# A graph layer's kernel: the edge layer's output kept in HBM by the first pass, the loads of each convolution's last two halves on two queues, and three blocks of semaphore clears taken away

## The chip, the cores and the metric

One Trainium2 chip, one core of it. The metric is the device time of one launch in microseconds; lower is better. An engine's queue (SPq, ACTq, POOLq) issues DMAs, all of which run on the core's 16 DMA engines. "Half" is 512 edges or nodes, "pair" two halves, "tile" 128 rows.

## The reference

50000 nodes and 50000 edges with 96 channels, edges sorted by destination, 4 numbers of edge data. All float32.

```python
node_feat = mlp(x, W_node)                    # mlp: relu(h @ W + b), then batch norm over all rows
edge_feat = mlp(edge_attr, W_edge)
message = mlp(concat([x[src], x[dst], edge_feat]), W_msg)
x = layernorm(x + segment_sum(message, dst) + node_feat)
deg = segment_sum(ones, dst) ; dinv = deg ** -0.5          # with self loops
h = prelu(gcn_conv(x, src, dst, W1, b1), a)
h = prelu(gcn_conv(h, src, dst, W2, b2), a)
out = layernorm(x + h)
```

## The kernel before

The edges are padded to 50176 = 49 pairs = 98 halves = 392 tiles. Five stages follow each other, each a block with its own semaphores.

**First pass** (0 to 80 us). The edge layer is computed for its batch statistics only. For each of 98 halves SP loads the 5 x 512 edge data (`ea`), PE multiplies (L627), ACT writes the relu to one of four buffers `h4` (L746), DVE takes `bn_stats` (L297). Meanwhile POOL already gathers source rows for the message pass. The batch norm of the edge layer is then folded into the weights `w_ef`, so that the message pass needs only the relu.

**Message pass** (to 770 us), 49 pairs. POOL gathers x[src] into `msg`, 8 gathers a pair and 7 pairs ahead (L585), and two tiles of x[dst] a pair, the "near" ones, into `g_dst` (L598), for which it waits until `d_sum[0]` has counted the pair before the last. The other six tiles of x[dst] a pair are not gathered: SP loads the window of x that holds the destinations (`x_win`, L565) and the row of destinations, sent to 96 partitions (`dst_i`, L554), DVE makes 0/1 matrices of it (`hot_x`, L383), and PE multiplies the two (L696). `dst_i` is a single buffer: SP reloads it for the next half when DVE has made its matrices of this one. For each half PE also transposes the source rows (L669), recomputes the edge layer at the even half for both halves (L680, 4 recorded instructions), whose relu ACT writes to `feat` (L783), makes the message products (L655 to L657), transposes the near rows (L691) and runs the node layer (L710). ACT writes the relu of the products to `msg` (L756) and stores it to the table `rows` by the pair (L768). SP's order within a half is: read two or four window starts into registers, `dst_i`, the edge data of two halves (even half only), `xc`, the windows.

**First layer** (811 to 1221 us), **convolution layer 1** (1228 to 1745 us) and **2** (1751 to 2275 us). A convolution gathers 4 tiles of source rows for each of 98 halves (L1171, 784 in both layers), stores them to `rows`, and loads four windows of `rows` (`l_win`, L1203, SP) for each half, one for each tile; DVE makes 0/1 matrices (L1252), PE sums (L1332 to L1354), ACT and DVE finish, and ACT stores `z` or `out`. A half's window loads wait until the rows of the half after it have been stored.

Behind each of the last four stages stands a block of its own in which POOL clears the stage's semaphores (L91) while the other engines wait at its end: 85, 35, 47 and 47 semaphores.

Of the kernel before, what the change touches and what calls it, by code (L numbers as in the profile page):

```python
# [6 lines left out]
C = 96  # L7
# [12 lines left out]
BLOCKS, IN_BLOCK = 7, 14  # L20

# [35 lines left out]
def build_program(nc, n, a, out):  # L57
# [15 lines left out]
    sq_tab = nc.dram_tensor("sq", [chunks, P], F32, kind="Internal").ap()  # L73

    with ExitStack() as ctx:
# [3 lines left out]
        def semaphores(c, prefix=""):  # L79
            held = []  # L80

            def sem(name):
                held.append(c.enter_context(nc.semaphore(prefix + name)))
                return held[-1]

            c.callback(clear, held)
            return sem, lambda name, n=2: [sem(f"{name}_{i}") for i in range(n)]
# [35 lines left out]
        with ExitStack() as c1:  # L123
# [6 lines left out]
            g_far = sb1("g_far", [P, HALF, C])  # L130
            g_cols = sb1("g_cols", [C, 2, COLS])
            feat = sb1("feat", [C + 1, COLS])
            ea = sb1("ea", [P, 2, COLS])
            xc = sb1("xc", [C + 1, 2, COLS])
            h = sb1("h", [C, COLS])
            h4 = [h[:], feat[0:C, :], g_cols[:, 0, :], g_cols[:, 1, :]]
# [8 lines left out]
            dst_i = sb1("dst_i", [XP, COLS], I32)  # L145
            hot_x = sb1("hot_x", [P, XW, COLS])
            node_w = sb1("node_w", [P, XW])
# [33 lines left out]
            mea_in = pair("mea_in", SLOTS); e_layer = pair("e_layer"); feat_set = pair("feat_set")  # L181
# [8 lines left out]
            ps_t, ps_d, ps_e, ps_n, ps_p, ps_s = bank[0], bank[1], bank[2:4], bank[4], bank[5:7], bank[7]  # L190
# [20 lines left out]
            def in_all(s):  # L211

                return (halves - s + 2 * SLOTS - 1) // (2 * SLOTS)

# [38 lines left out]
            def _(dve):  # L253
# [41 lines left out]
                def edge_stats(s, it):  # L295
                    dve.wait_ge(e_relu[s], it + 1)
                    V.bn_stats(st[:, bass.ds(it * (2 * SLOTS) + s, 1), :].rearrange("p a k -> p (a k)"),  # L297
                               h4[s % SLOTS]).then_inc(e_stat[s], 1)
# [15 lines left out]
                step(V.bn_stats(st[:, halves - 1, :], h4[(halves - 1) % SLOTS][:, 0:last_cols]), "e_stats")  # L314
# [59 lines left out]
                def hots(b, i):  # L374

                    q = i % 2
                    if later(b) or i:
                        dve.wait_ge(d_sum[1 - q], nth_of(b, i - 1) if i else b * (IN_BLOCK // 2))
# [8 lines left out]
                def node_stats(b, i):  # L387
                    dve.wait_ge(n_relu[i % 2], nth_of(b, i))
                    V.bn_stats(st[:, bass.ds(b * IN_BLOCK + i, 1), :].rearrange("p a k -> p (a k)"), h[:]).then_inc(n_stat[i % 2], 1)
# [113 lines left out]
            def _(sp):  # L503
# [5 lines left out]
                def edge_stats(s, it):  # L509
# [7 lines left out]
                    if peeled(it) and it == 0 and s == 2 * SLOTS - 1:  # L517
                        for to, of in loads:
                            sp.dma_start(to, of).then_inc(nodes_in, 16)
                prepass(sp, edge_stats)  # L520
                sp.wait_ge(edges_in, 16 * len(end_loads))

                def edge_features(half):

                    s, it = half
                    ats = [it * (SLOTS * COLS) + (s + k) * COLS for k in range(2)]
                    if not peeled(it):
                        ats = [sp.snap(at) for at in ats]
                    for k, at in enumerate(ats):
                        if not there((s + k, it)):  # L530
                            continue
                        if peeled(it) and it == 0:
                            sp.wait_ge(ea_used[s + k], in_all(s + k))
                            sp.wait_ge(ea_used[s + k + SLOTS], in_all(s + k + SLOTS))
                        else:
                            sp.wait_ge(e_layer[k], nth((s + k, it - 1)))
                            if not peeled(it):
                                sp.sem_inc(sp_passed, 1)
                        sp.dma_start(ea[32 * (s + k):32 * (s + k) + 5, 0, :], a["eaT"][:, bass.ds(at, COLS)]).then_inc(mea_in[s + k], 16)
                edge_features((0, 0))  # L540

                def messages(s, it):
# [5 lines left out]
                    if not peeled(it):  # L548
                        at, more = sp.snap(at), sp.snap(more)
                    lows = [sp.value_load(ends_i[0:1, 1, bass.ds(it * (SLOTS * HALF) + s * HALF + u, 1)], min_val=0, max_val=n_pad - 1)  # L550
                            for u in range(near(s), HALF)]
# [3 lines left out]
                    if q == 0:  # L555
                        edge_features(ago(s, it, -2))
# [12 lines left out]
            def _(pool):  # L569
# [3 lines left out]
                for i, one_of in enumerate((ones[:], feat[C:C + 1, :], xc[C:C + 1], msg[:, :, CNT:CNT + 1])):  # L573
# [43 lines left out]
            def _(pe):  # L617
# [21 lines left out]
                def products(half):  # L639
# [5 lines left out]
                    pe.wait_ge(feat_set[q], nth(half))  # L645
# [6 lines left out]
                    for u in range(HALF):  # L652
# [4 lines left out]
                        last = T.matmul(o, feat[:, e], w_ef[:], start=False, stop=True)  # L657
                    last.then_inc(pre[q], 1)

                def messages(s, it):  # L660
# [3 lines left out]
                    if there(here):  # L664
# [9 lines left out]
                        if q == 0:  # L674
                            for k in range(2):
                                pe.wait_ge(mea_in[s + k], it * 16 + 16)
                            if not first:
                                pe.wait_ge(feat_set[1], nth(last_one))
                            for k in range(2):
                                T.matmul(ps_e[k][0:C, :], w_edge[32 * (s + k):32 * (s + k) + 5, :], ea[32 * (s + k):32 * (s + k) + 5, 0, :],  # L680
                                         start=True, stop=True).then_inc(e_layer[k], 1)
# [58 lines left out]
            def _(act):  # L740
                def edge_stats(s, it):
                    act.wait_ge(ea_used[s], it + 1)
                    if later(it) or s >= SLOTS:
                        other = (s + SLOTS) % (2 * SLOTS)
                        act.wait_ge(e_stat[other], it + s // SLOTS)
                    nc.scalar.activation(h4[s % SLOTS], ps_pre[s % SLOTS][0:C, :], ACT.Relu).then_inc(e_relu[s], 1)  # L746
# [24 lines left out]
                def messages(s, it):  # L771
# [5 lines left out]
                    if there(here):  # L777
                        act.wait_ge(turned[q], nth(here))
                        if first:
                            act.wait_ge(steps, when["e_stats"])  # L780
                        nc.scalar.copy(g_cols[:, 0, :], ps_t[0:C, :]).then_inc(src_cols[q], 1)
                        act.wait_ge(e_layer[q], nth(here))
                        nc.scalar.activation(feat[0:C, :], ps_e[q][0:C, :], ACT.Relu).then_inc(feat_set[q], 1)  # L783
                    if there(last_one) and q == 0:
                        store(last_one)
                    if there(here):
# [3 lines left out]
                        nc.scalar.activation(h[:], ps_n[0:C, :], ACT.Relu).then_inc(n_relu[q], 1)  # L790
# [15 lines left out]
        with ExitStack() as c3:  # L806
            z_res = c3.enter_context(nc.sbuf_tensor("z_res", [P, chunks, C], F32))
            with ExitStack() as c2:
                first_layer(nc, maker(c2, "l0_"), *semaphores(c2, "l0_"), c2, groups, chunks, a, rows, area, z_tab[0], x1_tab, bank,
                            iota_f, part_f, lo_i, flag_i, w_node, comb, msx, nsc, z_res, sqs)  # L810
            for layer in (1, 2):
                with ExitStack() as c2:  # L812
                    conv_layer(nc, maker(c2, f"l{layer}_"), *semaphores(c2, f"l{layer}_"), c2, layer, groups, chunks, a, out, rows, area,
                               z_tab[layer - 1], z_tab[1] if layer == 1 else None, x1_tab, sq_tab, bank, iota_i, iota_f, part_f, ident,
                               ends_i, lo_i, pool_sems[layer], flag_i, w2, z_res, sqs, dinv)


def first_edges(nc, lo_i, tile, n, most):
# [668 lines left out]
```

## Time and profile before

| | |
|---|---|
| median of 3 runs | 2284.8 us (2245.1, 2284.8, 2294.73) |
| profiled execution | 2281.55 us, span 2279.7 us |
| busy | PE 87%, PEld 77%, DVE 66%, POOL 60%, ACT 39% |
| mean granted clock of PE | 0.918 |
| DMA | 387.78 MB, 170 GB/s |

The profile is one execution. 1.00 of the granted clock is TensorE's 2.4 GHz, 0.50 is 1.2 GHz; a value between is a mixture. Times in rows are microseconds from the span's start.

### The profile page before, as it was taken

To read this page: it belongs to the slowest core of one execution; us is meant where nothing else is said; L and a number is where in the kernel's file an instruction comes from. 1 tells how busy PE (TensorE), PEld (TensorE's weight loads), DVE (VectorE), ACT (ScalarE), POOL (GpSimd) and SP (SyncE) were. 2 spreads that over 40 slices of the span, in tenths; PEclk is the share of its full clock that TensorE was granted. 3 is DMA by queue.
4 is the path that set the end of the run, shared out by engine and by line. 5 is a ranking of instruction groups with operands and counts; after the bars stand their busy time and mean duration, and the time that the engine had idled before them with its cause. 6 is when DMAs were issued, how large, how long until landed. Compare 5 with 4: busy or idle time off the path is not lost. (4 is left out here: it accounts for less than half of the span.)

```text
span 2279.7 us, 52339 instructions
## 1 busy us (share of the span) xinstructions
PE 1991.5 (87%) x14240; PEld 1752.5 (77%) x14240; DVE 1494.0 (66%) x5739; ACT 894.3 (39%) x2945; POOL 1366.4 (60%) x1485
## 2 busy tenths in 40 slices
PE   8889999999999569999993788888874799998997
PEld 4577787878787458888882778878874799998997
DVE  8734666655656869999993566565664566666665
ACT  6413332322223137777772121121221344444544
POOL 6666777766631013333335777777773777777772
PEclk9969999997889779999996998998997899999999
DMA  2336676655645247777773777777774899898896
GB/s 63 92 99 155 166 172 156 168 146 142 147 115 135 63 135 226 226 224 224 226 226 104 171 178 179 179 179 178 181 179 99 192 218 219 217 219 215 218 220 154
DMA packets 567276, 387.78 MB, mean 170 GB/s; under 512 B 365041, under 2 KB 512649, under 8 KB 567006
## 3 DMA queue, kind: packets, MB, share of 16 engines
q1 hardware_dynamic: 356908, 224.37, 37.7%
q0 software_dynamic: 53440, 101.51, 19.3%
q10 hardware_dynamic: 156658, 58.70, 9.8%
q8 instruction: 120, 1.97, 0.4%
q14 instruction: 150, 1.23, 0.2%
HBM read 248.79 MB, written 135.55 MB: 169 GB/s over the span
## 5 line engine op out<-in xcount | busy, mean ns | idle before, releaser
L1171 POOL DMA_INDIRECT l_g_rows<-z,ends_i x784 | 747.5, 953 | 276.3 <-issue 238.5
L1252 DVE TENSOR_SCALAR l_hot<-iota_i,l_win 96x128 f32<-96x128 int32 x1568 | 334.6, 299 | 339.3 <-DMA l_win<-rows 332.4
L1332 PE MATMUL bank<-ident,z_res 128*96 128x128 f32 x1568 | 334.3, 297 | 169.7 <-DVE l_hot L1252 168.8
L585 POOL DMA_INDIRECT msg<-in_x,ends_i x392 | 371.1, 947 | 124.7 <-issue 119.2
L1332 PEld LDWEIGHTS bank<-ident,z_res 128*96 128x96 f32 x1568 | 227.7, 176 | 190.9 <-DVE l_hot L1252 142.4
L1333 PE MATMUL bank<-l_hot,l_win 97*96 97x128 f32 x1568 | 323.1, 289 | 0.0
L1334 PE MATMUL bank<-l_hot,l_win 96*96 96x128 f32 x1568 | 321.5, 288 | 0.0
L947 POOL DMA_DIRECT2D x<-l_x_rows x98 | 73.6, 751 | 335.3 <-ACT l_x_rows L1107 335.3
L1389 ACT ACTIVATE z_res<-bank,dinv 128x96 f32<-128x96 f32 x392 | 101.2, 341 | 415.4 <-PE bank L1343 415.4
L393 DVE COPY g_cols<-bank 96x512 f32<-96x512 f32 x98 | 67.3, 687 | 258.6 <-PE bank L696 245.9
L1333 PEld LDWEIGHTS bank<-l_hot,l_win 97*96 97x96 f32 x1568 | 234.8, 177 | 0.0
L1334 PEld LDWEIGHTS bank<-l_hot,l_win 96*96 96x96 f32 x1568 | 232.8, 176 | 0.0
L1047 PE MATMUL bank<-l_hot,l_win 96*97 96x128 f32 x1568 | 189.2, 274 | 13.8 <-DVE l_hot L977 13.8
L1047 PEld LDWEIGHTS bank<-l_hot,l_win 96*97 96x97 f32 x1568 | 183.6, 165 | 15.2 <-issue 15.2
L756 ACT ACTIVATE msg<-bank 128x384 f32 (+1 forms) x98 | 48.2, 491 | 363.4 <-PE bank L657 360.8
L1065 PEld LDWEIGHTS bank<-comb,l_y 98*128 98x128 f32 x784 | 125.4, 190 | 67.0 <-issue 67.0
L383 DVE TENSOR_SCALAR hot_x<-dst_i,dinv,node_w 96x128 f32<-96x128 int32 x588 | 160.8, 353 | 23.4 <-DMA dst_i<-in_dst_row 22.7
L696 PE MATMUL bank<-hot_x,x_win 96*96 96x128 f32 x1176 | 168.2, 300 | 8.9 <-DMA x_win<-in_x 8.9
L598 POOL DMA_INDIRECT g_dst<-in_x,ends_i x98 | 94.4, 964 | 135.1 <-PE bank L696 111.2
L655 PE MATMUL bank<-w_src,g_cols 96*128 96x96 f32 x784 | 162.6, 291 | 6.7 <-issue 6.7
L655 PEld LDWEIGHTS bank<-w_src,g_cols 96*128 96x128 f32 x784 | 126.8, 203 | 47.5 <-issue 47.4
L696 PEld LDWEIGHTS bank<-hot_x,x_win 96*96 96x96 f32 x1176 | 154.5, 185 | 10.4 <-DMA x_win<-in_x 10.3
(213 smaller groups left out, 4143.8 us busy)
## 6 DMA issues: line engine op xcount, KB each, us to landing
l_win<-rows SPq DMA_DIRECT2D x1176, 73.5 KB, 2.1
rows<-l_g_rows SPq DMA_DIRECT2D x196, 192.0 KB
x_win<-in_x SPq DMA_DIRECT2D x294, 72.0 KB
rows<-msg ACTq DMA_DIRECT2D x49, 392.0 KB
xc<-in_xT SPq DMA_DIRECT2D x98, 192.0 KB
l_xc<-in_xT SPq DMA_DIRECT2D x98, 192.0 KB, 3.4
x<-l_x_rows POOLq DMA_DIRECT2D x98, 192.0 KB, 2.9
z<-z_res POOLq DMA_DIRECT2D x98, 192.0 KB, 3.6
```

The costliest lines, as they stand in the source:

```text
L383: V.tensor_scalar(hot_x[0:XP, w, u * P:(u + 1) * P], dst_i[:, u * P:(u + 1) * P], firsts[0:XP, bass.ds(at + u, 1)], node_w[0:XP, w:w + 1], ...
L585: nc.gpsimd.indirect_dma_start(msg[:, c, 0:C], None, a["x"], bass.IndirectOffsetOnAxis(ends_i[:, 0, c:c + 1], axis=0)).then_inc(gathered[g ...
L655: T.matmul(o, g_cols[:, 0, e], w_src[:], start=True, stop=False)
L696: last = T.matmul(ps_d[0:C, u * P:(u + 1) * P], x_win[:, q, u, w, :], hot_x[0:XP, w, u * P:(u + 1) * P], start=(w == 0), stop=(w == XW - 1))
L1047: last = T.matmul(ps_a[h % 2][0:C + 1, u * P:(u + 1) * P], win[:, h % WS, u, w, 0:C + 1], hot[0:XP, h % 2, u * XW + w, :], start=(w == 0), ...
L1065: last = T.matmul(of_tile(h, u), y[:, h % 2, u * P:(u + 1) * P], comb[:], start=True, stop=True)
L1171: nc.gpsimd.indirect_dma_start(g_rows[:, h % GS, u, :], None, z_of, bass.IndirectOffsetOnAxis(ends_i[:, 0, c:c + 1], axis=0)).then_inc(gat ...
L1252: V.tensor_scalar(hot[0:XP, h % 2, u * XW + w, :], iota_i[0:XP, :], float((h * HALF + u) * P), win[0:XP, s, u, w, DST:DST + 1], ALU.add, A ...
L1332: T.matmul(to, z_res[:, h * HALF + u, :], ident[:], start=True, stop=False)
L1333: T.matmul(to, win[0:C + 1, h % WS, u, 0, 0:C], hot[0:C + 1, s, u * XW, :], start=False, stop=False)
L1334: last = T.matmul(to, win[0:XP, h % WS, u, 1, 0:C], hot[0:XP, s, u * XW + 1, :], start=False, stop=True)
L1389: nc.scalar.activation(z_res[:, t, :], ps_z[h % 2][:, u * C:(u + 1) * C], ACT.Copy, scale=dinv[:, t:t + 1]).then_inc(z_set, 1)
```

## The change

1. **Edge features.** In the first pass ACT writes the relus to eight buffers (`h_edge`: four in `feat`, two in `g_cols`, two in `hot_x`), and SP stores each pair from them to a new HBM table, 49 stores of 96 x 4 KB (19.27 MB in all). ACT waits for the store of a round before it writes over a buffer. In the message pass the four L680, the L783 and the edge-data loads of each pair go; SP loads a half of the table (96 x 2 KB, 192 KB) into one of four slots of `feat` instead, once for each half, between `dst_i` and `xc`, after the products of four halves ago. SP's, ACT's and DVE's first writes to the shared buffers wait for all the stores. `g_far`, `h` and `dst_i` now lie in other tiles' space.
2. **Window starts.** SP's two or four register loads of a half become one multiple load.
3. **Clearing.** The block behind the message pass stays. The three behind the first layer (35) and the convolutions (47 each) go; POOL clears the 35 in convolution 1 after its last gather, and the others are not cleared.
4. **Last halves.** In both convolutions SP loads only the windows of tiles 0 and 1 of halves 96 and 97; ACT issues those of tiles 2 and 3, at the head of its step 95.

```diff
+            feat = sb1("feat", [C + 1, SLOTS, COLS])
-            h4 = [h[:], feat[0:C, :], g_cols[:, 0, :], g_cols[:, 1, :]]
+            dst_i = ea[0:XP, 1, :].bitcast(I32)
+            h_pairs = [feat[0:C, 0:2], feat[0:C, 2:4], g_cols[:], hot_x[0:C]]
+            h_edge = [h_pairs[i // 2][:, i % 2, :] for i in range(2 * SLOTS)]
...
+                def edge_layer_out(k, it):
+                    for s in (2 * k, 2 * k + 1):
+                        sp.wait_ge(e_relu[s], it + 1)
+                    sp.dma_start(feat_tab[bass.ds(pair_at, 1), :, :].rearrange("o c e -> (o c) e"),
+                                 h_pairs[k].rearrange("c k e -> c (k e)")).then_inc(h_out[k], 16)
...
+                def features(s, it):
+                    if peeled(it) and it == 0 and s == 0:
+                        for k in range(SLOTS):
+                            sp.wait_ge(h_out[k], 16 * pairs_in_all(k))
+                        sp.wait_ge(steps, when["e_stats"])
+                    if later(it):
+                        sp.wait_ge(pre[s % 2], nth((s, it - 1)))
+                    sp.dma_start(feat[0:C, s, :], feat_tab[bass.ds(pair_at, 1), :, s % 2 * COLS:(s % 2 + 1) * COLS].rearrange("o c e -> (o c) e")).then_inc(feat_in[s], 16)
...
-                    if q == 0:
-                        edge_features(ago(s, it, -2))
+                    features(s, it)
...
-                            for k in range(2):
-                                T.matmul(ps_e[k][0:C, :], w_edge[32 * (s + k):32 * (s + k) + 5, :], ea[32 * (s + k):32 * (s + k) + 5, 0, :],
-                                         start=True, stop=True).then_inc(e_layer[k], 1)
...
+                        act.wait_ge(e_stat[s], it)
+                        act.wait_ge(h_out[s // 2], it * 16)
...
-                        act.wait_ge(e_layer[q], nth(here))
-                        nc.scalar.activation(feat[0:C, :], ps_e[q][0:C, :], ACT.Relu).then_inc(feat_set[q], 1)
...
+        for one in used:
+            pool.sem_clear(one)
...
+            tiles = HALF if h < halves - LAST else HALF // 2
...
+        def last_loads(h):
+            s = h % WS
+            lows = values_of_row(nc, lo_i[0:1, h * HALF + HALF // 2:(h + 1) * HALF], area + (chunks - 1) * SPAN, mybir.EngineType.Activation)
+            landed = min(h + 1, halves - 1)
+            act.wait_ge(rows_in[landed % GS], 16 * (landed // GS + 1))
+            act.wait_ge(summed, h - WS + 1)
+            for u, low in enumerate(lows):
+                act.dma_start(win[0:XP, s, HALF // 2 + u], rows[bass.ds(low, SPAN), :].rearrange("(p w) c -> p w c", w=XW)).then_inc(win_in[s], 16)
...
         for i in range(halves + 2):
+            if i == halves - LAST - 1:
+                for h in range(halves - LAST, halves):
+                    last_loads(h)
```

## Rows read from the trace of the kernel before

**Rows 1.** Windows: length; PE, PEld, DVE, ACT, POOL busy; PEclk, DMA share, GB/s.

```profile
5.00:6.00 1.00, 0.00 (x0) 0.00 (x0) 0.59 (x4) 0.00 (x0) 0.00 (x0) 1.00 0.96 318
...
10.00:78.00 68.00, 67.07 (x195) 37.06 (x190) 62.81 (x106) 55.71 (x96) 51.54 (x55) 1.00 0.22 55
...
174.00:377.00 203.00, 199.11 (x1494) 163.95 (x1494) 127.95 (x459) 68.26 (x134) 151.83 (x161) 1.00 0.68 165
...
88.80:759.10 670.30, 644.14 (x4330) 529.08 (x4329) 385.58 (x1395) 195.92 (x382) 409.31 (x431) 0.91 0.59 144
...
855.00:1197.00 342.00, 342.00 (x2229) 284.71 (x2228) 316.87 (x1029) 257.13 (x1203) 126.92 (x171) 1.00 0.76 225
```

**Rows 2.** Timeline (start, duration, engine, line), PE, one pair at full clock.

```profile
300.35 0.60 PE L669 MATMUL bank<-ident,msg 128*96 128x128 f32 x4
...
306.58 1.10 PE L680 MATMUL bank<-ea,w_edge 5*96 5x512 f32 x4
...
312.33 0.60 PE L669 MATMUL bank<-ident,msg 128*96 128x128 f32 x4
```

**Rows 3.** Timeline, PE, message pass at half clock.

```profile
542.65 0.56 PE L656 MATMUL bank<-w_dst,g_cols 96*128 96x96 f32 x2
...
559.30 2.02 PE L680 MATMUL bank<-ea,w_edge 5*96 5x512 f32 x4
```

**Rows 4.** Timeline, PE, near transposes of pairs 0, 41 and 48.

```profile
88.81 0.66 PE L691 MATMUL bank<-ident,g_dst 128*96 128x128 f32 x2
...
670.69 0.39 PE L691 MATMUL bank<-ident,g_dst 128*96 128x128 f32 x2
...
759.12 0.38 PE L691 MATMUL bank<-ident,g_dst 128*96 128x128 f32 x2
```

**Rows 5.** Timeline, POOL, near gathers of pairs 7 and 17.

```profile
188.47 0.94 POOL L598 DMA_INDIRECT g_dst<-in_x,ends_i  x1 [0.30 <-issue]
...
314.22 0.94 POOL L598 DMA_INDIRECT g_dst<-in_x,ends_i  x1 [0.30 <-issue]
```

**Rows 6.** Waits of POOL's near gather: total us, times, longest in us.

```profile
POOL g_dst L598 <- PE bank L696: 111.2, 20, 13.8
```

**Rows 7.** Timeline, SP's queue and DVE, the destination rows of one pair.

```profile
302.90 0.32 SPq L554 DMA_DIRECT2D dst_i<-in_dst_row  x1
...
308.76 0.32 SPq L554 DMA_DIRECT2D dst_i<-in_dst_row  x1
...
312.41 2.14 DVE L383 TENSOR_SCALAR hot_x<-dst_i,dinv,node_w 96x128 f32<-96x128 int32 x8
```

**Rows 8.** Timeline, ACT and DVE, between first pass and message pass.

```profile
79.99 1.28 ACT L749 ACT_TABLE_LOAD   x1
...
86.30 1.11 DVE L383 TENSOR_SCALAR hot_x<-dst_i,dinv,node_w 96x128 f32<-96x128 int32 x4
```

**Rows 9.** Page's part 6, DMA issues: KB each, us from issue to landing.

```profile
l_win<-rows SPq DMA_DIRECT2D x1176, 73.5 KB, 2.1
...
z<-z_res POOLq DMA_DIRECT2D x98, 192.0 KB, 3.6
```

**Rows 10.** Timeline, DVE and POOL, first instruction behind three clearing blocks.

```profile
811.47 0.14 DVE L961 MEMSET l_squares<- 128x96 f32 x1 [6.71 <-PEq L91]
...
1227.75 1.01 POOL L1171 DMA_INDIRECT l_g_rows<-z,ends_i  x1 [6.74 <-POOLq L91]
...
1751.06 0.94 POOL L1171 DMA_INDIRECT l_g_rows<-z,ends_i  x1 [31.08 <-POOLq L91]
```

**Rows 11.** Timeline, ACT's queue, ACT and DVE, last halves of both conv layers.

```profile
1730.79 0.37 ACTq L1391 DMA_DIRECT2D z<-z_res  x1
...
1731.81 1.64 DVE L1252 TENSOR_SCALAR l_hot<-iota_i,l_win 96x128 f32<-96x128 int32 x8
...
2256.93 0.20 ACT L1403 ACTIVATE l_dev<-l_dev 128x4 f32<-128x4 f32 x1 [1.22 <-DVE l_dev L1284]
...
2256.82 1.65 DVE L1252 TENSOR_SCALAR l_hot<-iota_i,l_win 96x128 f32<-96x128 int32 x8
```

More of the change, by code:

```diff
@@ L77, in maker, with semaphores @@
             return lambda name, shape, dt=F32: c.enter_context(nc.sbuf_tensor(prefix + name, shape, dt))
-        def semaphores(c, prefix=""):
-            held = []
+        def semaphores(c, prefix="", held=None):
+            cleared_here = held is None
+            held = [] if cleared_here else held
             def sem(name):
@@ L84, in sem @@
                 return held[-1]
-            c.callback(clear, held)
+            if cleared_here:
+                c.callback(clear, held)
             return sem, lambda name, n=2: [sem(f"{name}_{i}") for i in range(n)]
@@ L527, in edge_features @@
                     if not peeled(it):
[L528 to L539, printed above, removed]
@@ L540, in _ @@
-                edge_features((0, 0))
+                        pair_at = sp.snap(pair_at)
+                    if peeled(it) and it == 0 and s == 0:
+                        for k in range(SLOTS):
+                            sp.wait_ge(h_out[k], 16 * pairs_in_all(k))
+                        sp.wait_ge(steps, when["e_stats"])
+                    if later(it):
+                        sp.wait_ge(pre[s % 2], nth((s, it - 1)))
+                        if not peeled(it):
+                            sp.sem_inc(sp_passed, 1)
@@ L742, in edge_stats @@
                     act.wait_ge(ea_used[s], it + 1)
[L743 to L746, printed above, removed]
+                    if later(it):
+                        act.wait_ge(e_stat[s], it)
+                        act.wait_ge(h_out[s // 2], it * 16)
+                    nc.scalar.activation(h_edge[s], ps_pre[s % SLOTS][0:C, :], ACT.Relu).then_inc(e_relu[s], 1)
                 prepass(act, edge_stats)
@@ L807, in build_program @@
             z_res = c3.enter_context(nc.sbuf_tensor("z_res", [P, chunks, C], F32))
-            with ExitStack() as c2:
[L809 to L815, printed above, removed]
@@ L818, in first_edges @@
-def first_edges(nc, lo_i, tile, n, most):
-    return nc.values_load_multi_w_load_instructions(lo_i[0:1, tile:tile + n], engines=(mybir.EngineType.SP,), min_val=0, max_val=most,
-                                                    skip_runtime_bounds_check_because="built on the chip as a count or as a fixed sum")[1]
+            used = {0: [], 1: [], 2: []}
+            with ExitStack() as until_l1:
+                with ExitStack() as c2:
+                    first_layer(nc, maker(c2, "l0_"), *semaphores(until_l1, "l0_", used[0]), c2, groups, chunks, a, rows, area, z_tab[0], x1_tab, bank,
+                                iota_f, part_f, lo_i, flag_i, w_node, comb, msx, nsc, z_res, sqs)
+                with ExitStack() as c2:
+                    conv_layer(nc, maker(c2, "l1_"), *semaphores(ctx, "l1_", used[1]), c2, 1, groups, chunks, a, out, rows, area,
+                               z_tab[0], z_tab[1], x1_tab, sq_tab, bank, iota_i, iota_f, part_f, ident,
+                               ends_i, lo_i, pool_sems[1], flag_i, w2, z_res, sqs, dinv, used[0])
@@ new lines, in build_program, with values_of_row @@
+            with ExitStack() as c2:
+                conv_layer(nc, maker(c2, "l2_"), *semaphores(ctx, "l2_", used[2]), c2, 2, groups, chunks, a, out, rows, area,
+                           z_tab[1], None, x1_tab, sq_tab, bank, iota_i, iota_f, part_f, ident,
+                           ends_i, lo_i, pool_sems[2], flag_i, w2, z_res, sqs, dinv, [])
+def values_of_row(nc, row, most, engine=mybir.EngineType.SP):
+    return nc.values_load_multi_w_load_instructions(row, engines=(engine,), min_val=0, max_val=most,
+                                                    skip_runtime_bounds_check_because="node numbers, or made on the chip as a count or a fixed sum")[1]
```

59 lines of the change are left out of this document (33 added, 26 removed).

## Prediction

> **What bounds the kernel now.** I read the windows of each stage first, then the timeline inside them, then the waits of the engine that seemed to set the pace. In the message pass PE is busy for 644 of 670.3 us at a mean granted clock of 0.91, and a window at full clock in the middle of it has PE busy for 199 of 203 us [rows 1]. The reader is to see there that nothing else is near its limit: POOL 152 of 203, DVE 128, DMA share 0.68. One pair at full clock takes 312.33 - 300.35 = 11.98 us of PE, and the edge layer is 1.10 of them [rows 2]. POOL needs 125.75 us for ten pairs, 12.58 each (ten gathers), which is more than PE's 11.98 [rows 5]. So the two are close: PE comes behind POOL because it has lost time, and POOL, which may only be about two pairs ahead, waited 111 us in 20 waits for PE's sums [rows 6]. What PE lost can be counted: from pair 0 to pair 41 it took 670.69 - 88.81 = 581.9 us [rows 4] where 41 x 11.98 is 491.2, so 90.7 us. A mean clock of 0.91 means that 18% of the time ran at the lower level (0.50, 1.2 GHz); half of 18% of 581.9 is 52. The other 38 are waits.
>
> The first pass is paced by PE, DVE and ACT (67, 63 and 56 busy of 68 us) and its DMA is nearly idle: 0.22, 55 GB/s [rows 1]. The blocks that the change removes stand between the stages with nothing beside them, except behind convolution 1 (below).
>
> **Part 1, first pass.** Added: 49 stores, 19.27 MB. The traffic that is there already is 55 GB/s. The rate the stores may reach is not in the trace, so I bound it: a short window shows 318 GB/s at share 0.96; the first layer, long and with large transfers, 225 GB/s at 0.76, which is 296 at share 1; the message pass, with many small ones, 165 at 0.68, which is 243 [rows 1]. 19.27 MB at (318 - 55), (296 - 55) and (243 - 55) GB/s take 73, 80 and 103 us. The room for them runs from the first relus at about 11 us to 86.30, where DVE starts its first hot matrices, which must now wait for all stores: 75 us. So the message pass starts 2 us earlier at best (nothing gained: other work ends at 79.99 to 86.30 as now [rows 8]), 5 later by the middle rate, 28 later by the lowest. I take 4, since the stores have 4 KB rows like the large transfers. ACT's new wait for a buffer's store costs only what this sum says already: it has eight buffers, four pairs of slack.
>
> The Trainium skill ("DMA: Bandwidth & Descriptors", Specifications) gives about 358 GB/s as what HBM allows one core; by that 19.27 MB would take 64 us and hide entirely, so the 4 would be 0. The trace has shown 318 for a microsecond [rows 1], which neither reaches nor contradicts it.
>
> **Part 1, message pass.** Removed from PE: 1.10 us in a pair, so 10.88 are left. Removed from ACT: two relus, which are not on the path. Added: a 192 KB load for each half where 2 x 10 KB a pair were, (384 - 20) KB a pair; over 12 us that is 31 GB/s on 165, DMA share 0.68 to about 0.81. The next bound is the loop of the single `dst_i`: SP issues it at 302.90 for the even half and at 308.76 for the odd; DVE's matrices start 3.65 us later and take 2.14, and then the next load goes: 5.86 + 3.65 + 2.14 + 0.18 (from the end of the matrices to the next issue, as a choice for the handshake) = 11.83 us a pair [rows 7]. That is 0.15 below PE's pair now and 0.95 above PE's new pair. The even side holds SP's slow reading of four or two window starts; made one multiple load, I take 0.5 off it, and it cannot take off more than 5.86 - 3.65 - 1.11 (the four matrices of [rows 8]) = 1.1. So the new loop is 10.7 to 11.8, and I take 11.2: 0.1 under the middle, because `features` comes behind `dst_i` in SP's queue and delays only `xc` and `x_win`, whose use is later. The waits that `features` adds (products of four halves ago) are long over when SP comes there.
>
> With 11.2 for a pair, POOL's 12.58 paces where PE has no losses to catch up. POOL's floor: near(7) was issued at 188.47 [rows 5], near(41) cannot be before 188.47 + 34 x 12.58 = 616, and PE uses it about 4 later, 620. PE's own path: 88.81 + 4 + 41 x 11.2 + 38 (waits) + 49 (18% of some 545 us at half speed) = 639. The later one holds: PE's. After pair 41 POOL has only two gathers a pair and falls out; before, the seven last pairs took 759.12 - 670.69 = 88.4 [rows 4], which is 7 x 11.98 + 4.6; now 7 x 11.2 + 4.3 = 83. So the last pair is at 722 where it was at 759: **-37 us**. Bounds: 620 + 83 = 703 if the losses fall where PE waits for POOL anyway (-56), and 759 - 48 x 0.15 + 4 = 756 if the loop stays at 11.83 (-3).
>
> **Part 3, clearing.** Gaps that hold a block: 6.71 us before DVE's first instruction of the first layer (85 semaphores, no transfer to wait for), 6.74 of POOL before convolution 1 (35) and the same place behind convolution 1 (47) [rows 10]. In the second, a z store must land first, 3.6 us from its issue [rows 9], 0.75 of which ran before POOL was idle: 6.74 + 0.75 - 3.6 = 3.9 for 35 semaphores. From (35, 3.9) and (85, 6.71): 0.056 us for each; if the block's barriers cost nothing it would be 6.71/85 = 0.079. A removed block saves its clears and one barrier, which I put at 0.75 within 0 to 1.5. So 35: 2.0 to 2.8 + 0.75; 47, twice: 2.6 to 3.7 + 0.75. The sum in the middle is **-9.9**, bounds -7 to -13. The 35 clears put into convolution 1 stand behind POOL's last gather, where POOL is idle for 31.08 us [rows 10]; if this cover were gone they would cost 2.4.
>
> **Part 4, last halves.** Now SP issues all eight loads of halves 96 and 97. In convolution 1 the hot matrices of half 96 start at 1731.81, while ACT's store of z for half 93 is issued at 1730.79 [rows 11]; ACT's step 95 follows it, so its loads go from 1731.2 and land 2.1 later [rows 9], plus handshakes and the second of two issues: hots at about 1734.6 instead of 1731.81. PE works without a pause then, so part is absorbed: +2.3. In convolution 2 ACT ends its step 94 at 2257.13 (2256.93 + 0.20) but the hots of half 96 start at 2256.82 [rows 11]; with 0.5 for the first load and 2.1 to land they start at 2260 to 2260.6, 3.2 to 3.8 later, and ACT's parts(95) come behind its waits: +3.3. Sum **+5.6**. Bounds: -2 (SP's serial issue of 0.6 each is what held the last half) to +8.
>
> Here a rule bears: the Trainium skill ("DMA: Bandwidth & Descriptors", Issuing engines are not separate DMA queues) says that DMAs from several engines run on the same 16 DMA engines and only the sequencer's issue time is saved. By it the split can gain no more than a few issues; the rows agree in that the landing of 2.1 us [rows 9] stays, and add that ACT comes later than SP.
>
> **Sum**, against the profiled execution: 2281.55 - 37 - 9.9 + 5.6 = **2240 us**. This execution is 3.3 under the median of three (2284.8); the three spread over 2%, so I leave it uncorrected.
>
> **Rivals.**
>
> A. *The loop of `dst_i` keeps the pair at 11.83* (the added load slows its landing as much as the multiple load quickens SP). For: the 3.65 us of landing and the DMA share 0.81. Against: SP's reads go for certain. Time: 2281.55 - 3 - 9.9 + 5.6 = 2274.
>
> B. *The stores saturate the first pass* at 243 GB/s: start 28 later instead of 4. PE's path passes it on, 2240 + 24 = 2264. For: the gathers' small packets share the engines. Against: 296.
>
> C. *POOL's floor holds*: losses of clock and waits fall where PE would wait for POOL. 2240 - 19 = 2221. For: PE is now behind POOL for long stretches, and 0.7 us a pair gained lets it catch up. With the clearing bounds, 2215 to 2221.
>
> D. *The clock, the slower side.* With 1.1 us less work in 12.58 PE idles 11% wherever POOL paces, and it idles for the loop too. The clock fell at 542.65, where PE was working on products, and the edge matmuls took 2.02 instead of 1.10 us after it [rows 3]; so it falls now already without a long pause. Each 100 us more at the lower clock costs about 48 us less what PE's idle time covers. It decides from 2240 to the slower side (2330) if some 190 us more of the message pass run at 0.50, a share of 50% instead of 18%: 2240 + 190/2 = 2335. For: it is a mechanism without a bound in the trace. Against: the first layer and the long window at clock 1.00 [rows 1]. The Trainium skill ("TensorE: Matmul & The Clock Gate", What's actually happening) calls the throttled state the default, which activity releases; by that rule less work on PE could only hold it at the lower level longer, and the fall at 542.65 with PE at work shows that activity alone does not describe it here.
>
> E. *The split does not do what its name says*: ACT's loads go later than SP's and nothing is saved. That is in my sum; if ACT were instead early, -2 instead of +5.6: 2232.
>
> **How the numbers follow.** The forecast (own range 2228 to 2252) 0.40, A 0.22, B 0.08, C 0.19, D 0.06, E 0.05. About 2% (45.7 us) is what a measurement of this kernel can tell from no change: 2239.1 and 2330.5 are the edges. Forecast: 0.42 of its 0.40 lies below 2239.1; C and E lie below; with a small part of the others (clearing at its bound) that makes faster 0.45, slower 0.06 (D), same 0.49. Range: C with all bounds reaches 2205, A 2277; 2205 to 2277 leaves out D and a tail, less than 2 in 10.
>
> **What would show it.** In the profile after: no L680 and L783; PE's pair at full clock 10.9 us busy and 11.2 long; DMA near 290 GB/s until about 90 us; the last near transpose of the message pass near 722; the mean clock of that window 0.91 as now; POOL's wait for PE's sums near nothing, and a wait of PE for near gathers or hot matrices in its place; behind the first layer and convolution 1 gaps 3 to 4 us shorter; hots of half 96 two to four us later against the end. Wrong it would be by DVE's wait for `dst_i` over 60 us (A), a first message half after 105 us (B), or a clock under 0.85 (D).

## The result: slower by 2.4%, and the profile after

The median of the changed kernel is 2318.2 us (2315.7 to 2323.1, four runs) beside 2268.0 for the kernel before (2245.1 to 2294.7, four runs): ratio 1.0237, interval 1.0184 to 1.0291. So the change is slower for certain; whether by more than 2%, the interval leaves open. The forecast was 2240 with 2205 to 2277. The profiled execution took 2323.07 us, its span 2321.3.

The two spans differ by 41.6 us. The first step is to cut both at the same events and take differences (us; the first column ends at the first near transpose, the message pass at the last one, the convolutions at the first gather of the next stage or at the last `out` store):

| | to first near transpose | message pass | to the first layer | first layer | conv 1 | conv 2 | end |
|---|---|---|---|---|---|---|---|
| before | 88.8 | 670.3 | 52.4 | 416.3 | 523.3 | 522.8 | 5.8 |
| after | 112.3 | 681.1 | 53.4 | 414.5 | 527.3 | 530.1 | 2.6 |
| difference | +23.5 | +10.8 | +1.1 | -1.8 | +4.0 | +7.3 | -3.2 |

So the first pass, where I had written +4, and the message pass, where I had written -41 (37 less at its end and 4 later at its start), hold the miss. The windows of the changed kernel, in the columns of [rows 1]:

```profile
10.00:78.00 68.00, 66.17 (x144) 24.09 (x138) 48.67 (x80) 38.25 (x70) 51.55 (x55) 1.00 0.77 236
174.00:377.00 203.00, 180.34 (x1260) 156.53 (x1259) 112.19 (x396) 45.59 (x89) 142.71 (x150) 0.89 0.77 178
112.30:793.40 681.10, 599.25 (x4137) 523.05 (x4136) 388.06 (x1398) 148.56 (x287) 405.76 (x426) 0.88 0.72 168
344.50:347.90 3.40, 3.40 (x16) 3.40 (x17) 0.00 (x0) 0.00 (x0) 2.48 (x4) 0.50 0.86 217
347.90:351.00 3.10, 3.10 (x15) 1.87 (x13) 2.00 (x6) 0.59 (x1) 2.49 (x3) 0.64 0.24 55
```

Against [rows 1], the first pass moves 236 GB/s where it moved 55, but DMA share is 0.77, not full (it was 0.96 for a microsecond there). 33 of the 49 stores of 393 KB are issued in these 68 us, 191 GB/s. The instruction counts of DVE and ACT fall from 106 and 96 to 80 and 70: the pass itself runs slower. The stretch 174 to 377, all at 1.00 before, now has PE idle for 23 us of 203 and a clock of 0.89, though PE has less to do. The waits say for what (total us, times, longest):

```profile
POOL g_dst L619 <- PE bank L709: 118.4, 26, 14.4
PE bank L709 <- DMA x_win<-in_x: 57.4, 31, 3.8
PEld bank L648 <- DMA ea<-in_eaT: 42.8, 44, 2.5
DVE hot_x L395 <- DMA ea<-in_dst_row: 21.9, 32, 2.2
```

POOL still waits for PE as in [rows 6] (111.2 then). New are PE's 57 us for `x_win` (8.9 before), and 43 us in the first pass in which PE's weight loads waited for the small edge-data loads; PE itself is busy for 66.2 of the 68 us there. From its sixth pair on the message pass has a rhythm of two pairs: 10.75 us for one, mostly 14 to 17.5 for the next. One slow one, in order of time (L576 loads `dst_i`, L563 the features, L582 `xc`, L586 the windows, L709 is PE's sum with them):

```profile
331.05 1.91 PE L709 MATMUL bank<-hot_x,x_win 96*96 96x128 f32 x16
...
335.46 0.32 SPq L576 DMA_DIRECT2D ea<-in_dst_row  x1
336.03 0.32 SPq L563 DMA_DIRECT2D feat<-edge_rows  x1
...
337.05 1.86 SPq L586 DMA_DIRECT2D x_win<-in_x  x4
...
344.48 3.73 PE L709 MATMUL bank<-hot_x,x_win 96*96 96x128 f32 x16 [2.33 <-DMA x_win<-in_x]
...
348.00 1.92 PE L723 MATMUL bank<-xc,w_node 97*96 97x512 f32 x2
```

The four windows are issued last of the half, at 337.05, and PE can use them at 344.48, 2.33 us after it was ready. Then the same 16 matmuls take 3.73 us where those at 331.05 took 1.91: the window 344.50 to 347.90 above has the clock at 0.50 (1.2 GHz), the next 3.1 us at 0.64. The wait of 2.3 us, with 3.4 x 0.50 + 3.1 x 0.36 = 2.8 of clock, makes 5.1 of the 5.5 us by which this pair is longer.

The joints between the stages, in the form of [rows 10], and the last two halves of convolution 2, in the form of [rows 11]:

```profile
1261.28 1.01 POOL L1189 DMA_INDIRECT l_g_rows<-z,ends_i  x1 [4.25 <-POOLq L823]
...
1785.33 0.37 ACTq L1421 DMA_DIRECT2D z<-z_res  x1
...
1788.58 0.94 POOL L1189 DMA_INDIRECT l_g_rows<-z,ends_i  x1 [34.74 <-POOLq L826]
...
2300.95 1.65 DVE L1273 TENSOR_SCALAR l_hot<-iota_i,l_win 96x128 f32<-96x128 int32 x8 [3.41 <-DMA l_win<-rows]
2302.66 0.74 PE L1353 MATMUL bank<-ident,z_res 128*96 128x128 f32 x2 [2.35 <-DVE l_hot L1273]
...
2318.66 0.38 ACTq L1443 DMA_DIRECT2D out<-l_o_rows  x1
```

POOL's idle time in front of convolution 1 went from 6.74 to 4.25 us. Between the last z store and convolution 2 lie 3.25 us, where the kernel before had 6.80 (store at 1744.26), and 2.64 at the end for 5.83 (store at 2273.87):

```profile
1744.26 0.37 ACTq L1391 DMA_DIRECT2D z<-z_res  x1
...
2273.87 0.38 ACTq L1413 DMA_DIRECT2D out<-l_o_rows  x1
```

At the last halves DVE waits 3.41 us for windows that ACT issued at 2298.48, PE is idle for 2.35, and its next matmuls take 0.74 and 0.64 for 0.38: the clock again.

### The profile page after: what moved, and what is told of

Its sections match the earlier page's. It is cut to its first block and busy times, and to the rows that moved or that the text cites. A ratio compares the mean times of both kernels' runs of the same rounds, so it can differ in the third digit from the quotient of the medians.

```text
span 2321.3 us, 50983 instructions
## 1 busy us (share of the span) xinstructions
PE 1979.3 (85%) x14044; PEld 1753.5 (76%) x14044; DVE 1496.8 (64%) x5739; ACT 841.0 (36%) x2847; POOL 1369.2 (59%) x1485
## 5 line engine op out<-in xcount | busy, mean ns | idle before, releaser
L709 PE MATMUL bank<-hot_x,x_win 96*96 96x128 f32 x1176 | 186.5, 321 | 57.5 <-DMA x_win<-in_x 57.4
L709 PEld LDWEIGHTS bank<-hot_x,x_win 96*96 96x96 f32 x1176 | 168.4, 199 | 64.2 <-DMA x_win<-in_x 64.1
L1065 PE MATMUL bank<-l_hot,l_win 96*97 96x128 f32 x1568 | 189.2, 274 | 14.5 <-DVE l_hot L995 14.5
L395 DVE TENSOR_SCALAR hot_x<-ea,dinv,node_w 96x128 f32<-96x128 int32 x588 | 160.1, 355 | 22.4 <-DMA ea<-in_dst_row 21.9
L676 PE MATMUL bank<-w_src,g_cols 96*128 96x96 f32 x784 | 154.2, 279 | 11.9 <-issue 11.9
L677 PE MATMUL bank<-w_dst,g_cols 96*128 96x96 f32 x784 | 155.9, 282 | 0.0
```

Of the source, the lines that this page charges most:

```text
L395: V.tensor_scalar(hot_x[0:XP, w, u * P:(u + 1) * P], dst_i[:, u * P:(u + 1) * P], firsts[0:XP, bass.ds(at + u, 1)], node_w[0:XP, w:w + 1], ...
L676: T.matmul(o, g_cols[:, 0, e], w_src[:], start=True, stop=False)
L677: T.matmul(o, g_cols[:, 1, e], w_dst[:], start=False, stop=False)
L709: last = T.matmul(ps_d[0:C, u * P:(u + 1) * P], x_win[:, q, u, w, :], hot_x[0:XP, w, u * P:(u + 1) * P], start=(w == 0), stop=(w == XW - 1))
L1065: last = T.matmul(ps_a[h % 2][0:C + 1, u * P:(u + 1) * P], win[:, h % WS, u, w, 0:C + 1], hot[0:XP, h % 2, u * XW + w, :], start=(w == 0), ...
```

## Experiments

Times are medians; ratios are against the kernel before in the same rounds (its medians there 2272 to 2283). The experiments ran in four groups (1 to 4, 5 to 8, 9 to 11 with 13, and 12 with 14 and 15), each on another chip, so totals of different groups are better compared by their ratios. "Message pass" and "first near" are of the one profiled execution. Where the message pass has the same code they differ by up to 17 us: 670.3, 664.6 and 681.7 in the kernel before and experiments 2 and 3, 641.0 and 649.5 in 4 and 13, 608.0 and 625.0 in 10 and 15.

**1. The stored features without the other parts.** Blocks back, `LAST = 0`.

```diff
-LAST = 2
+LAST = 0
-*semaphores(until_l1, "l0_", used[0])   ... "l1_", "l2_"
+*semaphores(c2, "l0_")
```

> The changed kernel with parts 3 and 4 undone: the three clearing blocks are back and SP issues all loads of the last halves. Theory 1 (from the two traces: the first pass and the message pass cost 23.5 + 10.8 us, the split about 13 and the blocks give back about 8): some 36 us above the kernel before in its profiled state, near 2318, so about 5 under the changed kernel's 2323. Theory 2 (the loss is mostly in the last halves and in how the cores' tail is issued, the message pass differs only by its clock from run to run): at most 10 above the kernel before of the same rounds.

2326.3 us, ratio 1.0231 (1.016 to 1.030); first near 112.6, message pass 691.9. Theory 2 falls: part 1 alone, with the quicker window starts in it, carries the whole loss.

**2. Clearing alone.** The kernel before, with the three blocks taken out as in the change.

> The kernel before with only part 3 (three clearing blocks gone, 35 clears at the end of POOL's work in convolution 1). My prediction: 7 to 13 us less than the kernel before. Theory 1 from the traces: 6 to 9 less (2.5 in front of convolution 1, 3.2 at the end, about 2 between the convolutions). Rival: nothing, because what follows the blocks was waiting for landings all the same.

2260.2 us, ratio 0.9968 (0.992 to 1.001): too small for the total to show, but the rows do. Last z store to next convolution 3.24 for 6.80, end 2.61 for 5.83, in all kernels without the blocks 3.2 and 2.5 to 2.9. With 2.5 in front of convolution 1 that makes 9.3.

**3. The split alone.** The kernel before, with `last_loads`.

> The kernel before with only part 4 (ACT issues half of the loads of the last two halves). My prediction: +5.6 us (-2 to +8). Theory 1 from the traces: convolution 1 about +6 and convolution 2 about +7, +13 in all. Rival: no change, and the 4.0 and 7.3 us by which the two convolutions differ in the traces come from the change of the clears or from the execution.

2304.4 us, ratio 1.0125 (1.004 to 1.021). The message pass, which this kernel does not touch, took 681.7 here, so 11 of it are not the split's. A better measure is the time from the last gather of a convolution to its last store, over all profiles: convolution 1, six kernels without the split 24.9 to 29.4 (mean 26.4), eleven with it 28.2 to 34.2 (31.5); convolution 2, 30.1 to 35.4 (32.5) and 34.5 to 40.7 (37.2). The split costs 5.1 + 4.7 = 10 us over all kernels. The two kinds of kernel differ: with recomputed edge features it is 7.9 + 6.1 us (four profiles without it, two with), with stored ones 2.4 + 3.3 (two without, nine with), because the tails without the split are longer there (convolution 1: 28.6 against 25.2). Why they are longer is open.

**4. All but the stored features.** Parts 2, 3 and 4 on the kernel before.

```diff
-                    lows = [sp.value_load(ends_i[0:1, 1, ...]) for u in range(near(s), HALF)]
+                    lows = values_of_row(nc, ends_i[0:1, 1, ...], n_pad - 1)
```

> The kernel before with parts 2, 3 and 4 but its own edge layer, computed twice. Theory 1: +5 from parts 3 and 4, and 0 to -5 from the quicker window starts: 0 to 5 above the kernel before, 35 below the changed kernel. Theory 2 (the message pass is not what costs): within 10 of the changed kernel.

2260.1 us, ratio 0.9904 (0.985 to 0.996); message pass 641.0, and PE's wait for `x_win` is a single one of 0.5 us. Theory 2 falls, and the total is lower than either theory gave: the quicker window starts, a side line of my sum, seem to be the part that gains.

**5. Features' load behind the windows.** The line `features(s, it)` moved from behind `dst_i` to behind the `x_win` loads.

> The changed kernel with SP's load of the stored edge features moved behind the loads of x_win within the half. Theory 1 (the features' load stands in SP's queue, and its bytes in the DMA engines, ahead of x_win, whose late landing stops PE once in two pairs, 31 waits of 57 us, each with a stretch at half clock behind it): PE's wait for x_win falls below 20 us and the message pass from 681 to 650 or less. Theory 2 (the added bytes fill the DMA engines, whatever the order): the waits stay over 40 us and the message pass within 10 us of 681.

2302.2 us, ratio 1.0144 (1.005 to 1.024); message pass 661.4, PE's wait for `x_win` 45 us in 23 times. Between the two: the order is part of it, not all.

**6. Features loaded by ACT's queue.**

```diff
+                    elif there(ago(s, it, -2)):
+                        features(ago(s, it, -2))        # act.dma_start, behind message(last_one)
```

> The changed kernel with the features' loads issued by ACT, two halves ahead, right behind the message's relu. Theory 1 (order in SP's queue): as with the load moved behind x_win, the message pass at 650 or less. Theory 2 (bytes): within 10 us of 681.

2329.6 us, ratio 1.0256 (1.016 to 1.035); message pass 689.0, wait for `x_win` 62 us. Another queue does not help. That the bytes are in front of the windows there too is argued, not shown.

**7. Read, but not stored.** The stores and their waits left out; the message pass loads `a["xT"]` instead.

> The changed kernel without the first pass's stores; the message pass loads a slice of the transposed x of the same size in the place of the features, so its messages hold other numbers. Theory 1: the first near transpose is back at 89 (112.3 in the changed kernel), the message pass stays near 681 to 692, the total some 23 below the changed kernel's. Rival: the message pass loses its stalls as well, because it was the late start that put PE out of step with POOL.

2309.0 us, ratio 1.0161 (1.003 to 1.029, two runs); first near 86.7, message pass 697.4. The start is back, the stalls are not gone: the late start and the stalls are two effects.

**8. Stored, but not read.** The features' load and PE's wait for it left out; the products take what lies in the buffer.

> The changed kernel without the loads of the features and PE's wait for them: stores kept, nothing computed again, the products take what lies in the buffer. First near transpose at 112 as in the changed kernel. Theory 1 (the read back costs more than the matmuls that it saves): message pass 620 to 640, PE's wait for x_win under 10 us. Rival (the multiple load of the window starts, or PE's idle time without the edge matmuls, has upset the pass): 670 to 690 with half-clock stretches as in the changed kernel.

2278.8 us, ratio 1.0031 (0.999 to 1.008); first near 112.2, message pass 634.0. The reads cost 47 us by the profiles, and 2.1% or 47 us by the two ratios (39 by the medians). Even without them PE, which no longer runs the edge matmuls either, waited 36.6 us in 24 times for `x_win`.

**9. Half the bytes read.** `feat[0:48]` and 48 rows of the table; the rest of the products takes what lies in the buffer.

> The changed kernel with loads of half the features' bytes (48 of the 96 partitions, the other half of the products takes what lies there), same number and place of the loads. Message pass with full reads 681, without any 634. Theory of bytes: 655 to 660. Theory of the place in the queue (the issue and the wait for it, not the bytes): 675 or more.

2285.7 us, ratio 1.0110 (1.007 to 1.015); message pass 645.0, wait 34.5 us. With half the bytes 36 of the 47 us are gone by the profiles, 29 by the ratios: bytes count. That it is more than in proportion lies within the spread of single profiles. The theory of the place in the queue falls as the only cause.

**10. The windows first.** SP's order in a half:

```diff
                     lows = ...
+                    (wait for d_sum two halves ago; x_win loads)
                     (wait for DVE's matrices of the last half; dst_i load)
-                    features(s, it)
                     (xc load)
-                    (wait for d_sum two halves ago; x_win loads)
+                    features(s, it)
```

> The changed kernel with SP's order in a half turned: x_win, dst_i, xc, features, instead of dst_i, features, xc, x_win. Theory of the chain (the windows come late because SP first waits for DVE's matrices to reload the single dst_i): PE's wait for x_win under 15 us, message pass 640 to 655. Theory of bytes: 660 or more, as with the features moved last (661). Rival within it: dst_i comes later by the issue of two or four windows, and DVE's wait for it takes the place.

2251.3 us (2247.3 to 2256.0, eight runs), ratio 0.9987; message pass 608.0, and no wait of PE for `x_win` is left. The waits now, the whole pass, and POOL's near gathers of pairs 7 and 37:

```profile
DVE hot_x L395 <- DMA ea<-in_dst_row: 88.2, 77, 2.4
POOL g_dst L619 <- PE bank L709: 46.6, 6, 10.9
PE bank L709 <- DVE hot_x L395: 19.1, 22, 1.7
```

```profile
111.80:719.80 608.00, 563.00 (x4139) 496.76 (x4138) 389.28 (x1395) 148.56 (x287) 403.83 (x426) 0.93 0.77 188
```

```profile
201.38 0.94 POOL L619 DMA_INDIRECT g_dst<-in_x,ends_i  x1 [0.30 <-issue]
...
577.13 0.94 POOL L619 DMA_INDIRECT g_dst<-in_x,ends_i  x1 [0.30 <-issue]
```

The same bytes, in less time (188 GB/s against 168), and 67 us less in the kernel. The late load is now the single `dst_i` of rival A: DVE waits 88 us for it in 77 times, but PE waits only 19 us for DVE's matrices, in 22 pauses of under 1.8 us, and the clock is 0.93. It does not set the pace. POOL does: its near gathers of pairs 7 and 37 lie 375.75 us apart, 12.52 a pair, which is its own pace in [rows 5] (12.58), and between the two it waited for PE once, for 0.3 us. In the changed kernel the same thirty pairs took 421 us. The chain was: DVE's matrices of the last half, then `dst_i`, features, `xc`, then the windows; the windows need none of that.

**11. Stores from ACT's queue**, right behind the relus.

```diff
-                    if s % 2 == 1 and later(it):
-                        edge_layer_out(s // 2, it - 1)      # SP
+                    if s % 2 == 1:                          # ACT, behind its activation
+                        (wait for e_relu of both halves; act.dma_start of the pair)
```

> The changed kernel with the first pass's stores issued by ACT right behind the relus, not by SP a round later. Theory 1 (SP's small edge-data loads wait behind the stores in its queue: PE waited 43 us for them): first near transpose at 95 or less (112.3 in the changed kernel). Theory 2 (the rate of the DMA engines, my rival B): still 107 to 115.

2300.8 us, ratio 1.0172 (1.009 to 1.025); first near 106.0, 258 GB/s at share 0.80 in the first pass. PE's weight loads hardly wait for the edge data any more (1.7 us), and 6.3 of the 23.5 us are gone, nearer to theory 2. But the edit brings a bound of its own: ACT waits for its two relus (1.08 us) and issues the store before the next, 1.75 us a pair or 86 us for 49, where the kernel before took 1.42 a pair. So the order in SP's queue is worth a quarter of the delay at least, and what is left here is not the rate of the DMA engines alone.

**12. Half the bytes stored**, nothing read; the products take what lies in the buffer.

> The changed kernel with half the bytes in each store (48 partitions) and nothing read back (the products take what lies in the buffer). First near transpose: 112 with the full stores. Theory of bytes: 20.3 MB less 9.6 MB at some 200 GB/s, back to 88 to 92, where the engines' own pace holds. Theory of latency (edge-data loads and buffers wait for a store's landing, however small): 103 or more.

2261.0 us, ratio 0.9942 (0.988 to 1.001, two runs); first near 97.8, between what the two theories gave. With none, half and all of the bytes it is 86.7, 97.8, 112.3: 11.1 us for the first half and 14.5 for the second, so there was no room in which the stores were free.

**13. Best of the parts.** The kernel before with parts 2 and 3.

> The kernel before with the three clearing blocks gone and the window starts read with one multiple load (parts 2 and 3): no stored features, no split. By the stage sums of the runs so far (message pass 641 against 664 to 682, 3 us at the end and 2 to 3 in front of each convolution, convolutions 12 us quicker than with the split) 2240 to 2250, 30 to 40 under the kernel before. Rival: the 641 of the one profile was a lucky draw of the clock, and it gains only the 9 of the blocks.

**2223.2 us**, ratio 0.9832 (0.978 to 0.988), 95 under the changed kernel. Its profiled execution was the slowest of its six (2253.2; the others 2218.5 to 2236.0), with a message pass of 649.5, so its other executions had a shorter one or fewer losses elsewhere. In that pass three stretches of 27.3 us ran at a clock of 0.50 with PE busy throughout (from 202.4, 420.9 and 676.9), as two did in the kernel before:

```profile
542.70:570.00 27.30, 27.30 (x107) 21.98 (x107) 9.16 (x34) 5.56 (x11) 13.36 (x15) 0.50 0.48 121
```

No pause of PE stands in front of them, and three successive pairs that hold one take 49 us in place of 36. Stretches of 27.3 us stand in the message pass of all six profiles of kernels that recompute the edge layer (one to three each) and in none of the eleven of kernels that do not. Why, no run tells.

**14. The same, windows first.**

> The kernel before with parts 2 and 3 (multiple load, no clearing blocks) and SP's windows ahead of dst_i; the edge layer computed twice as before. Theory A (the late windows are the harm of the added bytes alone; here they are in time already, no wait of PE for them in the profile): no change to 2223, message pass 640 to 650, or some us slower because dst_i comes later. Theory B (the order is better in any case): message pass 620 to 630, total 2200 to 2210.

2244.6 us (2224.1 to 2254.3), ratio 0.9852 (0.980 to 0.991); message pass 647.0. Theory A: without the features' bytes the windows were in time already, and the new order gains nothing. PE's undisturbed pair is 12.0 us here, below POOL's 12.5 already.

**15. Stored features, windows first, no split.**

> The changed kernel with SP's order turned (windows, dst_i, xc, features) and no split of the last halves. From 2251 with the split: minus 12, 2239. If it ends there, the split's price is the same 12 in both kernels, and the stored features with the order mended end 10 to 40 above the kernel that computes them twice in the same order.

2263.1 us, ratio 0.9959 (0.991 to 1.001). 2239 was expected. The tails of the convolutions were 1.5 and 7.0 us shorter than with the split, but the message pass took 625.0, with 99 us of DVE's waits for `dst_i`. It differs by 17 us from that of experiment 10, with the same code in it. POOL kept the same pace in both until pair 37 (577.1 and 578.5), PE fell 9 us behind between pairs 17 and 27, and the last seven pairs, which have no source gathers beside them, took 80.7 and 86.9. Why, stays open; the medians, 2251 and 2263, differ too. In both kernels the stored features end above experiments 13 and 14 (ratios 0.9987 and 0.9959 against 0.9832 and 0.9852).

## Why the prediction was wrong, by its own steps

**First pass: rival B, with its size.** The step that failed is the choice of 296 GB/s, "since the stores have 4 KB rows like the large transfers", and the room of 75 us counted as free. The step shows as 236 GB/s in all and 191 for the stores, at my lowest bound (188); the start moved by 23.5, rival B had 28. So B's rate came, but not by its reason, full engines: the share was 0.77, and experiment 11 moved 258 GB/s. The pass is a ring of small loads, PE, ACT and stores. With the stores in SP's queue the weight loads wait 43 us for edge data, with half the bytes 30, with the stores in ACT's queue 1.7 (experiments 12 and 11); how much of the rest is bytes and how much is the place in the queue is not parted. By the Trainium skill's figure of about 358 GB/s ("DMA: Bandwidth & Descriptors", Specifications) the term would have been 0, an estimate that the measured 236 and 258 GB/s do not bear out in this pass.

**Message pass, the main miss.** I wrote that `features` "delays only xc and x_win, whose use is later". That is the step that failed: the windows were the transfers with the least time to spare, and PE stopped for them 31 times. The traffic I added up (share 0.81 in the middle window) was right in size (0.77) and told nothing, because the harm is in when a transfer lands, not in the mean. The reads cost 47 us (the changed kernel against experiment 8; 9 agrees); without them the pass takes 634, and I had forecast 629. That this is close is luck: PE still waited 36.6 us for the windows there, while its undisturbed pairs took 10.75 and not 11.2. The loop of `dst_i`, from which I had the 11.2 (0.05 under the middle of 10.7 to 11.8, not 0.1), was not the next bound, and rival A's sign stayed away (DVE waited 21.9 us for `dst_i`, not over 60). What the removal of the edge matmuls is worth depends on what comes late next. In SP's old order it is 641.0 (recomputed, experiment 4) against 634.0 (neither recomputed nor read), 7 us and not the 1.1 x 49 = 54 that the matmuls take, and 7 is less than like passes differ by. With the windows first it is 647.0 (recomputed, experiment 14) against 608.0 and 625.0 (experiments 10 and 15), 22 to 39 us with the reads included (the pass of experiment 14 holds two of the long stretches at half clock, 26 us by the count in experiment 13), and then POOL's gathers hold the pass: rival C's floor, which I had priced at -19 for this change, is real but was out of reach behind the late windows. The 22 to 39 about pay for the 23 us of the first pass; that the totals still end higher is in part convolution 1, 526 us where experiment 14 has 520, which no run explains.

**Multiple load of the window starts.** I took 0.5 us a pair off the loop. In the kernels that recompute it is what gains most: with it the message pass took 641 to 650, without it 664 to 682, and experiment 13 is below experiment 2 by 37 us in the medians and 1.4% or 31 us in the ratios. SP comes to the windows earlier: PE's waits of 8.9 to 14 us for them are down to 0.5 or none. That this earliness and not something else is the whole gain was not isolated.

**Clearing.** -9.9 forecast, -9.3 in the rows: close, and so is the cover of the 35 moved clears (POOL is idle for 34.74 us there). But the -9.9 does not follow from its own terms: (2.4 + 0.75) + 2 x (3.2 + 0.75) makes 11, with bounds of 7 to 15, so the method was less close than the number. The total of experiment 2 alone does not resolve it.

**Split.** +5.6 forecast (-2 to +8), 10 measured (6 to 14 by kind of kernel). The mechanism was right, ACT comes later; missing was the clock: the late windows leave PE idle for 2.35 us, and its next matmuls take 0.64 for 0.38. How many of the missing 4 us that makes is not measured. The rule that queues of several engines share the same 16 DMA engines (the Trainium skill, "DMA: Bandwidth & Descriptors", Issuing engines are not separate DMA queues) is in keeping with this, and with experiment 6, where the loads from ACT's queue left the pass at 689.0 for 681.1.

**Clock: rival D had the sign but not the mechanism.** I let it start from PE idle at POOL's pace, evenly. It came from short stops at the windows: 0.88 instead of 0.91 over the pass, 0.12 x 681 = 82 us worth against 0.09 x 670 = 60. So of the stalls' price about 22 us is clock. The kind of fall changed too: the kernel before has two of the long stretches of experiment 13, at 542.7 and 621.2; in the changed kernel's pass the clock fell over twenty times, mostly for under 7 us. My condition for slower, 50% of the pass at the lower level, was far from met (24%). The 83 us between 2240 and the profile's 2323 are 19.5 in the first pass, 52 in the message pass, and 12 in the rest (+7.4 for -4.3, the split most of all). I had priced the rivals one at a time, and none priced the reads; even A and B together give 2298.

**What the total could hide.** The kernel before ranges from 2238 to 2315 us over all its runs here, some seventy, the changed one from 2316 to 2323, but over four runs. A difference of 10 us between two kernels is not to be read from a few totals.

## To carry to other kernels

For each load in a queue, ask how long before its use it is issued, and what an added load in front of it does to that; a mean DMA share says nothing of it. Issue first what has the least time to spare and needs no wait: moving the window loads ahead of a wait gave 67 us in the kernel that reads the features back, and nothing in the one that does not (experiments 13 and 14). Before taking work off the busiest engine, look which engine has the next longest pair: PE's went from 12.0 to 10.75 us, but POOL's gathers need 12.5, so of 54 us of matmuls 7 to 39 came back. Storing what could be computed again costs bandwidth on both sides, and in a pass that turns on small loads no bandwidth was free.

## Not expected of the hardware

- After a pause of PE of 2.33 us the clock was 0.50 in the window 344.50 to 347.90 and 0.64 in the next 3.1 us, so that the pause cost more than twice its length. In experiment 10 pauses of under 1.8 us went with a mean clock of 0.93.
- The clock also fell to 0.50 for 27.3 us with PE busy throughout (window 542.70 to 570.00), in all six profiles of kernels that recompute the edge layer and in none of the eleven others.
- 4 KB rows stored from SBUF in a pass with small loads beside them: 191 GB/s (236 with all else) at a DMA share of 0.77, and 258 with all else at 0.80 when another engine issues them.
- Half the bytes of a read took away 36 of the 47 us that it cost (29 by the ratios).
